# Turned context, x and first-layer mask loaded from DRAM, and a new order of steps

## The edit

Two arrays come in as additional inputs: `turned`, which holds the context and x of each batch entry with channels on the partitions (2 KB in a row for each partition and entry), and `mask0_t`, the first mask with its axes exchanged (512 bytes in a row). SyncE loads them into CXT and M0T for each pair. The ten transposes and three copies per pair that made these tiles, and their semaphores, are gone. The untransposed x, context and mask are loaded as before, and their waits now stand where each is first read. The strings of `ORDER` have been made anew for all four engines.

```diff
--- before.py
+++ after.py
@@ -64,14 +64,14 @@

 PER = dict(
     dve=15, pool=6,
-    xc_t=1, xc_sb=1, proj0=1, hi0=3, lo0=2, packed_t=6, qt_sb=3, kt_sb=3,
+    proj0=1, hi0=3, lo0=2, packed_t=6, qt_sb=3, kt_sb=3,
     o_raw=3, o_back=3, o_norm=3, o_t=2, ot_sb=2, res=2, var_in=2, rstd=2, x1=1,
     kv1=1, q1=1, hi1=3, hi1q=1, lo1=3, xm1=1, sq1=1, var1=1, std1=1, ms_t=1, xn1=1,
     x2=1, x2_t=1, x2_sb=1, c_hat=1, c_t=1, ct2_sb=2, proj2=1, hi2=3, lo2=3, x3=1,

-    x_in=16, c_in=16, m0_in=16, mx_in=16, s0_in=32, out_stored=16,
+    x_in=16, c_in=16, cxt_in=16, m0_in=16, m0t_in=16, mx_in=16, s0_in=32, out_stored=16,
     max_scores=28, max_read=28, exp_scores=28, exp_done=28, pv_done=28,
-    m_split=5, nm=3, m_t=3, m_sb=6, mask_t=1, mask_sb=1, opened=1, mask_set=16, mx_step=3, st_cols=1,
+    m_split=5, nm=3, m_t=3, m_sb=6, opened=1, mask_set=16, mx_step=3, st_cols=1,
     dve3=18, act3=2, x3_free=1,
     xh3=2, xh3_t=2, xnt3=4, xm3=1, xxx3=1, xxt3=2, mix3=5, t53=5, x53=5, wd3=1, ew3=1, ws3=1,
     proj3=7, k3_sb=1, v3_sb=1, r3_sb=1, g3_sb=1, vt3_sb=1, gt3=1,
@@ -84,14 +84,14 @@


 ORDER = {
-    "pe": "LAAAALALAAALALLALLALAALALAALALLLALLALAALLAALAAALAAAAAALAAAAAALAAALAAAAAAAAAAAAAAALAAAAAAAAAAAALALAALLAAAAAALAAALAAALAAAAAALAAAAAALAALAAAAAAAAAAAAAAA",
-    "act": "AAALALALAAAAALLALAAALLALLALLALAAAAAALLAAAAAAAALALALAAAAALAAAAAAAAAAALAAAALAAAALLAAAAAALAALALAAAAAAAAAAALLAALAAAAAAAAAL",
-    "pool": "LLLALLLLALLLAALALAAALLLLLLLAAALAALAALLAAAAAAAAALAALLAAAAAAAAAALLAAAAAAALLLAAAAA",
-    "dve": "ALLLAAAALLLLAALAAALAALAAAAAAALLLLLALLLAAAAALLALAAAAAAAAAAAAAAAAAAAAAAALAAAAAAAAAALAALLALLAALALALLAALALLALAAAAAAAAAAAAALAAAAALLAA",
+    "pe": "LALALAAALALLALLAALALALAALALLLALLALAAALALAAALLAAAAAAAAAALAAAALALAAAAAALAAAAAAAAAAAAAAAAAALAAAALAALAALAAAAALAAALAALAAAAAALAAAAAALAAAAAAAAAAAAAAAAAL",
+    "act": "LALALAAAALALALALAALALLLALALAALAAALAAAAAAAALAAAAAAALLALAAAAAAAAAAAAAALALAAAALAAALAALAAALLAAAAAAAAAAAAALLAALAAAAALAAA",
+    "pool": "LLAALLLALLLALAALAALLLALLLLLLALALAAAAAAALAALLAALALLLAAALAAALAAAAAAAAALAAAAAAAAAA",
+    "dve": "LLLAAAAALLLALAALAAAAAAAALALLALLLLAALLAALALALAAALAAAALAAAAAAAAAAAAAAAAAAAAAAAAAAAAAALLALLAALLLAALLALLAALALAAAAALAAAAAAALAAAAALAAA",
 }


-def build(nc, x, ctx_in, mask0, mask1, mask2, wall, w1, maaw2, decw2, rows, bcast, cols, gate,
+def build(nc, x, ctx_in, turned, mask0, mask0_t, mask1, mask2, wall, w1, maaw2, decw2, rows, bcast, cols, gate,
           ident, ident_h, ident_b, gsel, srep, out):
     with ExitStack() as ctx:
         def sb(name, shape, dt=F32):
@@ -272,6 +272,7 @@
         def _(sp):
             pair = lambda ap: ap.rearrange("(j c) t d -> j t c d", c=2)
             xv, cv, mv, ov = pair(x), pair(ctx_in), pair(mask0), pair(out)
+            tv, mtv = turned.rearrange("(j c) p n t -> j p c n t", c=2), pair(mask0_t)
             mxv = mask1.rearrange("(j c) o d -> j o (c d)", c=2)
             sv = ctx_in.rearrange("(j c) t d -> j c t d", c=2)

@@ -280,6 +281,14 @@
                 if j_free is not None:
                     sp.wait_ge(sem["mask_set"], at(j_free, "mask_set", 8))
                 sp.dma_start(M0[:, :, :], mv[j]).then_inc(sem["m0_in"], 16)
+                if j_free is not None:
+                    for c in BOTH:
+                        sp.wait_ge(seq[c]["proj0"], at(j_free, "proj0"))
+                    sp.wait_ge(sem["st_cols"], at(j_free, "st_cols"))
+                sp.dma_start(CXT[:, :, :, :], tv[j]).then_inc(sem["cxt_in"], 16)
+                if j_free is not None:
+                    sp.wait_ge(sem["mask_set"], at(j_free, "mask_set"))
+                sp.dma_start(M0T[:, :, :], mtv[j]).then_inc(sem["m0t_in"], 16)
                 if j_free is not None:
                     sp.wait_ge(seq[0]["x1"], at(j_free, "x1"))
                     sp.wait_ge(seq[1]["x1"], at(j_free, "x1"))
@@ -444,21 +453,8 @@
                             [wcol(weights, n) for n in range(NC)], bias).then_inc(seq[c]["res"], 1)


-                pe.wait_ge(sem["c_in"], at(j, "c_in"))
-                pe.wait_ge(sem["x_in"], at(j, "x_in"))
-                for c in BOTH:
-                    turn_two(c, C[:, c, :])
-                    turn_two(c, X[:, c, :], D).then_inc(seq[c]["xc_t"], 1)
-                    yield
-                pe.wait_ge(sem["m0_in"], at(j, "m0_in"))
-                for c in BOTH:
-                    last = pe.transpose(PB[:, 3, D + P * c:D + P * c + P], M0[:, c, :], ID[:, :])
-                last.then_inc(sem["mask_t"], 1)
-                yield
-                for c in BOTH:
-                    pe.wait_ge(seq[c]["xc_sb"], at(j, "xc_sb"))
-                    if c == 1:
-                        pe.wait_ge(sem["mask_sb"], at(j, "mask_sb"))
+                pe.wait_ge(sem["cxt_in"], at(j, "cxt_in"))
+                for c in BOTH:
                     project(PB[:, 2 + c, 0:D], [CXT[:, c, 2 + n, :] for n in range(NC)], [wcol("q0", n) for n in range(NC)], row("bq0"))
                     project(PB[:, 2 + c, D:D + P], [CXT[:, c, n, :] for n in range(NC)],
                             [wcol("kv0", n) for n in range(NC)], row("bkv0")).then_inc(seq[c]["proj0"], 1)
@@ -514,6 +510,7 @@
                         out_turn(0, 2, 1)
                     yield

+                pe.wait_ge(sem["c_in"], at(j, "c_in"))
                 for c in BOTH:
                     for a in range(2):
                         for k, dst in enumerate((PB[:, c, P * a:P * a + P], PB[:, c, D + P * a:D + P * a + P])):
@@ -867,13 +864,6 @@


                 for c in BOTH:
-                    act.wait_ge(seq[c]["xc_t"], at(j, "xc_t"))
-                    copy(two(CXT[:, c, :, :]), PB[:, c, :]).then_inc(seq[c]["xc_sb"], 1)
-                    yield
-                act.wait_ge(sem["mask_t"], at(j, "mask_t"))
-                copy(two(M0T[:, :, :]), PB[:, 3, D:2 * D]).then_inc(sem["mask_sb"], 1)
-                yield
-                for c in BOTH:
                     act.wait_ge(seq[c]["proj0"], at(j, "proj0"))
                     q = PB[:, 2 + c, 0:D].rearrange("p (h d) -> p h d", d=HD0)
                     k = PB[:, 2 + c, D:D + 64].rearrange("p (h d) -> p h d", d=HD0)
@@ -889,6 +879,7 @@
                 yield from keys_turned()
                 yield
                 act.wait_ge(sem["opened"], at(j, "opened"))
+                act.wait_ge(sem["m0_in"], at(j, "m0_in"))
                 set_mask_q(0)
                 yield
                 set_mask_q(1)
@@ -901,6 +892,7 @@
                 for m in range(6, 8):
                     set_mask_q(m)
                     yield
+                act.wait_ge(sem["m0t_in"], at(j, "m0t_in"))
                 for m in range(2):
                     act.wait_ge(sem["max_read"], at(j, "max_read", AT0 + 7 + m))
                     set_mask(m, M0T)
@@ -1307,6 +1299,7 @@

                 def add_norm0(c):

+                    dve.wait_ge(sem["x_in"], at(j, "x_in"))
                     dve.wait_ge(seq[c]["res"], at(j, "res", 1))
                     tt(XH[:, c, :], PB[:, 2 + c, D:2 * D], X[:, c, :], ALU.add).then_inc(seq[c]["dve"], 1)
                     dve.wait_ge(seq[c]["dve"], own("dve", c))
@@ -1405,6 +1398,7 @@

                 for c in BOTH:
                     yield
+                    dve.wait_ge(sem["c_in"], at(j, "c_in"))
                     dve.wait_ge(seq[c]["x1"], at(j, "x1"))
                     stats(c, C[:, c, :], 1e-5)
                 yield
@@ -1697,6 +1691,8 @@
             srep[h, d, d, h, :] = 1.0
     arrays = dict(
         x=a["x"], ctx_in=a["ctx_2048"], mask0=a["mask_Bx1xSxS2_ff0"].reshape(B, T, T),
+        turned=cat([a[n].reshape(B, T, NC, P).transpose(0, 3, 2, 1) for n in ("ctx_2048", "x")], axis=2),
+        mask0_t=a["mask_Bx1xSxS2_ff0"].reshape(B, T, T).transpose(0, 2, 1),
         mask1=a["mask_Bx1x2048_bf1"].view(np.uint8), mask2=a["mask_BxS2_bf1"].view(np.uint8),
         wall=wall, w1=w1, maaw2=L3("maa_w2").reshape(160, D), decw2=L3("decay_w2"), rows=rows, bcast=bcast, cols=cols,
         gate=L2("gate").reshape(1, 1), ident=ident, ident_h=ident.astype(np.float16),
```

## The program it belongs to

```python
def _gqa_forward(hidden_state, encoder_hidden_state, encoder_attention_mask, Wq, bq, Wk, bk, Wv, bv, Wo, bo, gamma, beta):
    b, l, _ = hidden_state.shape
    s = encoder_hidden_state.shape[1]
    q = hidden_state @ Wq + bq
    k = encoder_hidden_state @ Wk + bk
    v = encoder_hidden_state @ Wv + bv
    q = q.reshape(b, l, KVH, GROUPS, HD).transpose(0, 2, 3, 1, 4)
    k = k.reshape(b, s, KVH, HD).transpose(0, 2, 1, 3)
    v = v.reshape(b, s, KVH, HD).transpose(0, 2, 1, 3)
    scores = jnp.einsum('bkgld,bksd->bkgls', q, k) * scale
    scores = scores + encoder_attention_mask[:, :, None, :, :]
    attn = jax.nn.softmax(scores, axis=-1)
    out = jnp.einsum('bkgls,bksd->bkgld', attn, v)
    out = out.transpose(0, 3, 1, 2, 4).reshape(b, l, H)
    out = out @ Wo + bo
    x = out + hidden_state
...
x = _L0_xattn_ref(x, ctx_2048, mask_Bx1xSxS2_ff0, ...)
x = _L1_xattn_ref(x, mask_Bx1x2048_bf1, ctx_2048, mask_Bx1x2048_bf1, ...)
x = _L2_xattn_ref(x, ctx_2048, mask_BxS2_bf1, ...)
x = _L3_xattn_ref(x, ctx_2048, ..., 0)
```

## Baseline

| | before |
|---|---|
| time, median of 3 runs (lowest to highest) | 1441.98 us (1434.34 to 1442.04) |
| the profiled execution's own time | 1425.09 us |
| its span in the profile | 1423.1 us |
| mean granted TensorE clock, share of full speed | 0.803 |
| TensorE matmul busy | 1043.4 us (73%) |
| VectorE busy | 864.7 us (61%) |
| ScalarE busy | 715.5 us (50%) |
| GpSimd busy | 221.0 us (16%) |
| DMA, all queues | 14.99 MB, 16883 packets |

### Its profile

The page is one execution under the profiler, slowest core; times in us unless marked ns, Lnnn a source line. Parts: engine busy times, 40 slices in busy tenths (PEclk is TensorE's granted clock), DMA queues, the critical chain, the costliest instruction groups (busy, mean ns, idle before and its releaser), DMA issues. The chain is left out here.

```text
span 1423.1 us, 20449 instructions
## 1 busy us (share of the span) xinstructions
PE 1043.4 (73%) x8419; PEld 614.7 (43%) x8419; DVE 864.7 (61%) x1576; ACT 715.5 (50%) x1002; POOL 221.0 (16%) x316
## 2 busy tenths in 40 slices
PE   3566688587876788677886788767885878867774
PEld 2232454255442554335542554335542455424433
DVE  5373367844785458854677547854678447765353
ACT  2626465364735556175654557265563557445211
POOL 0020013101230012200240012300132002400120
PEclk9567889697786879789795978878796888969676
DMA  5000000000000000000000000000000000000000
GB/s 181 5 10 8 1 5 3 16 1 8 5 10 9 1 9 5 10 9 8 5 10 9 1 8 5 10 9 0 12 1 18 1 9 2 1 0 1 8 0 7
DMA packets 16883, 14.99 MB, mean 11 GB/s; under 512 B 6067, under 2 KB 15763, under 8 KB 16534
## 3 DMA queue, kind: packets, MB, share of 16 engines
q1 hardware_dynamic: 16790, 13.69, 3.1%
HBM read 11.59 MB, written 2.10 MB: 10 GB/s over the span
## 5 line engine op out<-in xcount | busy, mean ns | idle before, releaser
L1265 DVE TENSOR_REDUCE NM<-PB 128x4 f32<-128x1024 f32 (+1 forms) x224 | 259.1, 1221 | 53.4 <-PE PB L488 38.1
L832 ACT ACTIVATE PROB<-PB 128x1024 f32<-128x1024 f32 x224 | 216.5, 1026 | 36.0 <-PE PB L562 27.4
L811 ACT ACTIVATE QT<-PB 128x1024 f16<-128x1024 f16 x48 | 46.5, 1021 | 220.1 <-PE PB L366 220.1
L553 PE MATMUL PB<-KT,QT 25*128 25x256 f16 x512 | 70.2, 374 | 75.9 <-DVE NM L1265 66.3
L1167 POOL TENSOR_TENSOR RSTD<-VE,NHALF 128x2 f32<-128x2 f32 x16 | 11.9, 746 | 689.0 <-DVE VE L1522 689.0
L1189 POOL TENSOR_TENSOR A<-A,RR 128x512 f32<-128x512 f32 x64 | 81.3, 1271 | 234.0 <-DVE A L1592 234.0
L1592 DVE TENSOR_TENSOR_SCAN A<-WS,A 128x512 f32<-128x512 f32 x64 | 103.8, 1621 | 2.2
L366 PE MATMUL PB<-IDH,QN 128*128 128x128 f16 x768 | 66.4, 246 | 48.7 <-DVE QN L1284 42.1
L811 ACT ACTIVATE PB<-M 128x1024 f32<-128x1024 f32 x64 | 65.1, 1025 | 61.7 <-DVE NM L1265 49.2
L570 PE MATMUL PB<-PROB,V 128*32 128x256 f32 x1024 | 87.0, 469 | 10.4 <-DVE EX L1436 9.9
L353 PE MATMUL PB<-A,W 128*128 128x256 f32 (+1 forms) x224 | 79.5, 513 | 3.8 <-DVE T L1560 3.8
(11 more groups left out here) (228 smaller groups left out, 2108.6 us busy)
## 6 DMA issues: line engine op xcount, KB each, us to landing
W<-in_wall SPq DMA_DIRECT2D x1, 2272.0 KB, 11.0
X<-in_x SPq DMA_DIRECT2D x8, 256.0 KB, 2.8
C<-in_ctx_in SPq DMA_DIRECT2D x8, 256.0 KB, 2.8
out_x<-OUT SPq DMA_DIRECT2D x8, 256.0 KB, 2.2
M<-in_mask SPq DMA_DIRECT2D x8, 128.0 KB, 2.1
W<-in_wall SPq DMA_DIRECT2D x1, 1024.0 KB, 7.7
W<-in_wall SPq DMA_DIRECT2D x1, 640.0 KB, 6.0
MXR<-in_mask SPq DMA_DIRECT2D x8, 64.0 KB, 3.2
```

What stands on the lines that cost most here:

```text
L553: last = mm(PB[:, bank + b, D * k:D * k + D], QT[rows_, c, 4 * a + tt, :], KT[rows_, c, tt:8:4, :], start=True, stop=True)
L811: return act.activation(o, a, ACT.Copy, scale=scale)
L832: act.activation(PROB[:, slot:slot + 2, :], PB[:, bank:bank + 2, :], ACT.Exp).then_inc(sem["exp_done"], 1)
L1265: dve.tensor_reduce(dst, PB[:, bank:bank + 2, :].rearrange("p b (h s) -> p b h s", s=width), X_AXIS, ALU.max, negate=True).then_inc(sem["m ...
```

## A guess before measuring

The attention chain was taken to bound the kernel where the change acts. Seven starts gaining 13 us, less 2 us at the first start, gave 11 to 12 us: 1442 - 11.7, about 1430 us, with 1409 to 1448 as range.

## Timing with the edit

New time over old: 0.9948, so faster.

| | before | after |
|---|---|---|
| median of 20 runs each | 1434.01 us (1426.39 to 1442.09) | 1427.16 us (1422.84 to 1431.15) |
| ratio, 95% interval | | 0.9948 (0.9929 to 0.9967) |
| span in the profile | 1423.1 us | 1421.1 us |
| TensorE matmul, VectorE, ScalarE busy | 1043.4, 864.7, 715.5 us | 1038.9, 859.4, 705.7 us |
| DMA | 14.99 MB | 20.24 MB |

The change makes the kernel about 0.5% faster, 7 us. The median of 3 runs known ahead of the prediction, 1441.98 us, was 8 us above that of these 20. So the traces are compared stage by stage here, and the medians only with medians; where the other 5 us of the medians lie, no trace shows.

The account below looks back on a forecast made before the run.

Parts of the forecast that it names:

- What leaves the head of the attention should leave the stage nearly whole: At seven attention starts, 1.50 us of first transpose and 0.39 us of mask copy go: about 1.9 us each, 13 us.
- the copy of the turned mask: At the attention's head, the mask's copy of 0.39 us, on which the second projection was said to wait, goes.
- The argument from the first attention: Stages beginning with the first attention last 162.9 us, later five 164.9: layer 3 costs the interleaved stage only a few us.
- Layer 3's first steps contend for the same engines there: At the attention's head, layer 3's first steps use the same engines, so not all of the gain may come through.
- A net loss of 2 us at the first start: At the first start loads grow by 640 KB; the transposes gone there pay part, leaving an estimated net loss of 2 us.
- The new order can give or take about as much again: Across the stages, the new order of steps could add or remove about as much as the forecast gain, 11 to 12 us.
- The rival of a slower kernel: New order puts layer 3's steps ahead of attention's chain, 4 us more per seven stages: 1458 us; slower by over 1%, 0.15.
- Gains per stage add up: About 1.9 us saved at each of seven attention starts was taken to make 13 us over the kernel.

## Afterwards

### Why the prediction was right, and where its reasons were wrong

The forecast was 1430 us, some 12 us or 0.8% less than the 1442 known then, with 1409 to 1448 as the range and "within 1%" as the likeliest class. Measured were 1427.16 us and a ratio of 0.9948 (0.9929 to 0.9967), and the time lies in the range. The direction was right, the change well over half again too large (12 us forecast, 6.9 measured), and the reason was wrong. That the time itself came within 3 us is in part luck: the starting value of 1442 us, a median of 3 runs, was 8 us high, and the forecast change 5 us too large, so the two errors offset each other. The terms as stated add up to about 11.2 us and not to 11.7, which changes nothing.

**The main cause of the 0.5% is the new order of steps, not the removed work.** With the new order and the old transposes and copies kept, the kernel took 1422.81 us against 1430.48 for the kernel before, a ratio of 0.995 (0.9924 to 0.9977), the same as the full change. With the new loads and the old order it took 1426.93 us, a ratio of 0.9973 (0.9947 to 0.9999): by themselves the loads may be worth a quarter per cent, on top of the new order no gain of theirs shows. The traces show one place where the order acts: after the last exponentials of layer 0, TensorE reaches the K/V projections of layer 1 in 2.12 us instead of 4.56 (4.77 with the new loads and the old order). Before, a step of layer 3, the broadcast of its V for the scan, stood in between; TensorE in the fourth pair, before:

```profile
559.35 2.58 PE L494 MATMUL PB<-PROB,V 128*32 128x256 f32 x24 [0.91 <-DVE ON L1305]
561.85 1.69 PE L757 MATMUL PB<-VT,SREP 128*128 128x512 f32 x2
...
564.32 0.39 PE L520 MATMUL PB<-W,C 128*128 128x128 f32 x2
```

and after, where that broadcast (L754) has moved behind the first entry's K/V projections:

```profile
557.63 1.93 PE L490 MATMUL PB<-PROB,V 128*32 128x256 f32 x32 [0.91 <-DVE ON L1297]
...
559.78 0.39 PE L517 MATMUL PB<-W,C 128*128 128x128 f32 x2
...
562.91 1.02 PE L754 MATMUL PB<-VT,SREP 128*128 128x512 f32 x2
```

Most of these 2.44 us are lost again further on, and a whole stage is 0.61 us shorter (163.87 for 164.48 on average). In the traces that is 4.3 us over seven stages, and 2 us of the whole span. The trace of before is of an execution quicker than all 20 of its timed ones, so in which stretches the rest of the 6.9 us between the medians lies stays open.

Step by step:

- *"What leaves the head of the attention should leave the stage nearly whole", 1.9 us at each of seven starts, 13 us.* This is the step that failed. Of the 1.9 us, 0.39 were for the copy of the turned mask, but that ended 2.3 us before the second entry's projections began, which stood behind a transpose of layer 3, so nothing waited for it. The first query copy did come 1.39 us earlier, but the packed transposes of queries and keys behind it started 9.97 us into the stage, 9.99 in the kernel before and 9.99 with the old transposes under the new order: nothing came through. TensorE works through one fixed order in which layer 3's transpose of XH and projection of XM stand ahead of the attention's next steps, and these wait for VectorE's layer norm of the pair before. The idle time of 0.4 us ahead of the transpose of XH grew to 1.8. With 1.05 us taken out of layer 3's projection instead, the attention's packed transposes and its opening came 1.1 us earlier. The argument from the first attention (162.9 us alone against 164.9 with layer 3) was a comparison of whole stages and did not say who sets the head of one. The trace of the kernel before held that: from the first query copy to the opening of the score banks (the matmuls that start the PSUM banks of layer 0's scores) it took 6.39 us in the first attention, which runs alone, and 10.25 on average in the later ones.
- *Layer 3's first steps contend for the same engines there, so not all may come through.* Right, and it should have been the main line: past the packed transposes none came through.
- *A net loss of 2 us at the first start, because of 640 KB more to load.* The size was near at the opening of the score banks, 1.6 us later in the traces, and the cause was another. (The first attention ended 1.66 us later, but that end moved by 1.5 to 3.3 us between kernels with the same instructions there.) TensorE's first longer work starts at 20.82 us in both kernels, so it does not wait for the larger loads. After the change this work is the projections, and they run at half their later speed; with 44 transposes of the identity put ahead of them, and the same loads, they ran at full speed, and the score banks opened 4.0 us earlier.
- *The new order can give or take about as much again.* By itself it gave as much as the whole change. Its bad side was also seen: letting the attention's projections and packed transposes pass layer 3's head made the kernel 1.35% slower (1449.39 us), and the opening of the score banks as well 2.97% (1471.33 us), both with layer 3's projection of XM at a lower granted clock (0.57 and 0.50, where it was 1.00). The rival of a slower kernel, 1458 us by 4 us per stage, was of the right kind and size for an order that is not fitted, but did not happen.
- *Gains per stage add up.* They did not. With layer 3's head 1.1 us shorter the stages stayed at 163.76 us (163.87 after the change), and the eight exponentials of layer 0 took 15.9 us at a granted clock of 0.89 where they had taken 14.5 at 1.00. In the trace of the kernel before stages vary from 161.6 to 167.9 us, in the kernel after six of seven last 163.7 to 163.8; that goes with its narrower spread of times (1423 to 1431 us against 1426 to 1442). That the clock takes the gain back fits these rows; no run varied the clock by itself.

### What to carry to other kernels

When two streams share each engine in one fixed order, follow the order past the removed work to the next step that waits for the other stream: what is saved ahead of that step only lengthens the wait in front of it (here 1.39 us saved, 1.37 us waited). When a change comes with a new order, run the order alone first. Trace an execution near the median: the one of before here was quicker than each of the 20 runs behind its median, and most of the difference cannot be placed. And where TensorE's clock switches during a stage, read a saving at the end of the stage and not at the instruction, with the granted clock of each stretch beside it.

### What the runs showed of the hardware

- TensorE's first longer work ran at half rate for a time that differed with what it was. Where it began with ten f32 transposes (two kernels), the projections 2.2 us later took 1.39 and 1.64 us and were at full speed after that; where it began with the projections (five traces: the kernel after and four others with its loads and nothing put ahead of the projections) they took 2.07 to 2.08 us each time, and the packed transposes of the kernel after still took 1.03 instead of 0.62 us at 28.2 us, 7.4 us after the start. The granted-clock column says 1.00 for that stretch, while the durations say half of it. The Trainium skill, "TensorE: Matmul & The Clock Gate", in the section on the HAM clock gate, states that the idle array runs at 1.2 GHz and a busy one at 2.4; the 2.08 against 1.03 us agree with that ratio. With 44 f32 transposes of the identity from 12.44 us on, the projections at 20.85 us took 1.13.
- Dropping TensorE work can lower its speed afterwards: with the 2.2 us of transposes gone from the start, the projections and transposes that followed ran slower, and the opening of the score banks came at 33.5 us instead of 31.8.
- The same instructions took different times from one execution to the next: the first attention ended at 175.32 us in one trace, at a mean granted clock of 0.75, and at 178.65 in another, at 0.70. Stages of one trace of the kernel before took 161.66 us at 0.84 and 167.91 at 0.80.
- Three kernels with different heads had stages within 0.11 us of one another, 163.76 to 163.87 us, while one stretch of the same work took 14.5, 15.9 and 17.4 us at a granted clock of 1.00, 0.89 and 0.80.
